# Score and value products in a new order over the array's quadrants, query evictions shared with ScalarE, and a new order at the end of the last token group

### What is the reference?

```python
def reference(x, ctx_1024, mask, ...):
    # x, ctx_1024: (32, 64, 128) float32; one decoder layer
    x = layernorm(x + conv(x))           # u = LN(x); y = causal long convolution of u by FFT, plus u * D
    x = layernorm(x + xattn(x, ctx))     # cross attention: 16 heads of 64, causal, softmax, @ Wo + bo
    x = layernorm(x + ffn(x))            # router: 6 of 32 experts out of 4 of 8 groups, relu(x up)^2 down,
    return x                             #         plus a shared expert of width 256

def xattn(q_seq, kv_seq):
    q = (q_seq @ Wq + bq).reshape(32, 64, 16, 64)
    k, v = split(kv_seq @ Wkv + bkv)     # the same shape each
    scores = einsum('bqhd,bkhd->bhqk', q, k) / 8
    scores = where(key padded, -inf, scores); scores = where(causal, scores, -inf)
    return einsum('bhqk,bkhd->bqhd', softmax(scores), v).reshape(32, 64, 1024) @ Wo + bo
```

### Which lines change?

1. The 32 score products of a step (64x64 each) ran batch entry by batch entry, with array rows and columns of head parity: two of the four 64x64 quadrants in turn. Now they go in an order in which four neighbours use four quadrants; even heads go to PSUM bank 2 and odd heads to bank 3. The 32 products of attention and values run in an order that takes both row halves and both column halves in turn. Each block raises one semaphore at its end instead of one per batch entry.
2. VectorE adds the mask of both banks in one instruction of 1024 elements instead of two of 512.
3. The second and fourth query blocks (`queries(3)`, `queries(7)`) are evicted by ScalarE as two activations with a bias each. The first and third stay with VectorE.
4. The transpose of `x2` of a tile, its two ScalarE copies and its GpSimd rest move to the next step, behind the first query projection or the first half of the values, except for the last tiles. GpSimd's subtraction of the row maximum now goes before the rest of the weights' rounding.
5. In the last group of the experts: the up product of unit 17 goes ahead of the rest of unit 16; the rest of the rounding of the last two units is done by VectorE instead of GpSimd; the addition of `x2` is split in two halves (in all groups), and the transposes follow it by halves; the second half goes to another PSUM bank and is normalised by VectorE, while ScalarE normalises the first.

```diff
             def unit(g, c):                                     # GpSimd
+                if (g, c) in DVE_LOWS:                      # ((NG - 1, NC - 2), (NG - 1, NC - 1))
+                    return
...
             def step(q, s):                                 # GpSimd
...
-                weights_of(n, 0, weights_rest)
-                weights_of(n, 1, weights_rest)
+                x2_rest(n - LAGS - 1)
                 if t.live:
...
                     tt(m, m, over(st[:, 0, :], [P, H, S], 2), ALU.subtract).then_inc(pool_sub, 1)
-                if t3.live:
-
-                    pool.wait_ge(act_x2t, t3.n(2, 2))
-                    tt(x2t_lo[:, t3.cols(P)], x2t[:, t3.cols(P)], f32(x2t_hi[:, t3.cols(P)]), ALU.subtract).then_inc(pool_x2lo, 1)
+                weights_of(n, 0, weights_rest)
+                weights_of(n, 1, weights_rest)
+                if n >= NT - 1:
+                    x2_rest(n - LAGS)
...
             def step(q, s):                                 # ScalarE
+                def queries(k):
+
+                    act.wait_ge(pe_z, t.n(HP // 2, k + 1))
+                    for i in range(2):
+                        last = activation(qt[:, k - 1 + i, :], bank(k % 4)[:, i * 2 * P:(i + 1) * 2 * P], ACT.Identity, bias=bq_t[:, k - 1 + i:k + i])
+                    last.then_inc(act_zq, 1)
...
                 if t.live and s % 2 == 0:
                     keys(0)
+                x2_rounded(n - LAGS - 1)
+                if t.live and s % 2 == 0:
+                    keys(2)
+                    queries(3)
                 if t1.live:
...
                     activation(m, m, ACT.Exp).then_inc(act_exp, 1)
                 if t.live and s % 2 == 0:
-                    for k in range(2, HP, 2):
+                    for k in range(4, HP, 2):
                         keys(k)
+                    queries(7)
...
             def tail():                                     # ScalarE
...
-                final_norm(NG - 1, range(TPG))
+                final_norm(NG - 1, range(TPG // 2))
...
             def plus_x2(g):                                 # VectorE
 
                 dve.wait_ge(pe_down, g * NC + NC)
-                tt(y_sb, bank(DOWN), x2t[:, bass.ds(g * TG, TG)], ALU.add).then_inc(dve_y, 1)
+                for half in (slice(0, TG // 2), slice(TG // 2, TG)):
+                    tt(y_sb[:, half], bank(DOWN)[:, half], x2t[:, g * TG:(g + 1) * TG][:, half], ALU.add).then_inc(dve_y, 1)
...
             def tail():                                     # VectorE
+                for g, c in DVE_LOWS:
+                    dve.wait_ge(act_inhi, g * NC + (c + 1))
+                    dve.wait_ge(pe_down, g * NC + (c + 1 - 3))
+                    tt(in_lo[c % 3], inner_sl[c % IN_SLOTS], f32(in_hi[c % IN_SLOTS]), ALU.subtract).then_inc(dve_inlo, 1)
                 plus_x2(NG - 1)
                 final_stats(NG - 1, range(TPG))
+                dve.wait_ge(pool_fv, 2 * NG)
+                dve.wait_ge(out_stored, NG * 16)
+                g = NG - 1
+                for j in range(TPG // 2, TPG):
+                    ts(fin[:, j, :], bank(fin_bank(g, j))[:, j * P:(j + 1) * P], fmv[:, j, 0:1], frs[:, j:j + 1], ALU.subtract, ALU.mult).then_inc(dve_fin, 1)
...
                     some_routing(n, 1)                      # VectorE, step
-                    queries(3)
                     some_routing(n, 1)
                 if n == NT:
                     values()
+                if t.live and s % 2 == 0:
+                    queries(5)
                 if t1.live and s % 2 == 0:
                     sums()
-                if t.live and s % 2 == 0:
-                    queries(5)
-                    queries(7)
...
                     residual()
-                if n >= NT:
-                    some_routing(n, 1)
+                some_routing(n, 1)
                 if t3.live:
                     x2()
...
-                    for b in range(2):
-                        dve.wait_ge(pe_s, t.n(2, b + 1))
...
-                        tt(sm[t.slot][:, :, b, :], bank(2 + b).rearrange("p (h k) -> p h k", h=HP), over(mb, [P, HP, S], 1), ALU.add).then_inc(dve_masked, 1)
-                    dve.wait_ge(dve_masked, t.n(2, 2))
+                    dve.wait_ge(pe_s, t.n(1, 1))
+                    tt(sm[t.slot].rearrange("p c b k -> p c (b k)"), bank(2, 2).rearrange("p (c k) -> p c k", c=HP),
+                       over(maskb[:, 2 * n:2 * n + 2, :].rearrange("p b k -> p (b k)"), [P, HP, 2 * S], 1), ALU.add).then_inc(dve_masked, 1)
+                    dve.wait_ge(dve_masked, t.n(1, 1))
...
             def unit(g, c):                                 # TensorE
-                up(g, c)
+                if (g, c) != (NG - 1, NC - 1):
+                    up(g, c)
+                if (g, c) == (NG - 1, NC - 2):
+                    up(g, c + 1)
...
                             last.then_inc(pe_z, 1)          # TensorE, step
+                            if k == X2_BEHIND:              # 1
+                                x2_turned(n - LAGS - 1)
...
-                    for b in range(2):
-                        if s % 2:
-                            pe.wait_ge(dve_masked, t1.n(2, b + 1))
-                        if b and t2.live:
-                            pe.wait_ge(act_at, t2.n(1, 1))
-                            pe.wait_ge(dve_v, t2.n(2, 2))
+                    pe.wait_ge(dve_zq, n // 2 * 2 + 2)
+                    pe.wait_ge(act_zq, n // 2 * 2 + 2)
+                    if s % 2:
+                        pe.wait_ge(dve_masked, t1.n(1, 1))
+                    for i in range(2 * H):
+                        odd, side, b, four = (i + i // 2) % 2, i % 2, i // 4 % 2, i // 8
+                        rows, pair = slice(odd * DK, (odd + 1) * DK), 2 * four + side
                         tokens = slice(s % 2 * P + b * S, s % 2 * P + (b + 1) * S)
-                        for h in range(H):
-                            rows = slice(h % 2 * DK, (h % 2 + 1) * DK)
-                            last = mm(bank(2 + b)[(h % 2) * S:(h % 2 + 1) * S, (h // 2) * S:(h // 2 + 1) * S], qt[rows, h // 2, tokens], kt[rows, h // 2, tokens], start=True, stop=True)
-                        last.then_inc(pe_s, 1)
+                        last = mm(bank(2 + odd)[side * S:(side + 1) * S, (2 * four + b) * S:(2 * four + b + 1) * S], qt[rows, pair, tokens], kt[rows, pair, tokens], start=True, stop=True)
+                    last.then_inc(pe_s, 1)
                 if t2.live:
 
-                    if not t.live:
-                        pe.wait_ge(act_at, t2.n(1, 1))
-                        pe.wait_ge(dve_v, t2.n(2, 2))
-                    for b in range(2):
+                    pe.wait_ge(act_at, t2.n(1, 1))
+                    pe.wait_ge(dve_v, t2.n(2, 2))
+                    for i in range(2 * H):
+                        b, h = (i + i // 2) % 2, i // 4 * 2 + i % 2
                         keys = slice(b * S, (b + 1) * S)
-                        for h in range(H):
-                            last = mm(bank(4 + b)[(h % 2) * DK:(h % 2 + 1) * DK, (h // 2) * S:(h // 2 + 1) * S], v_sl[t2.two][keys, h, :], at[t2.two][keys, h, :], start=True, stop=True)
-                        last.then_inc(pe_o, 1)
-                if t3.live:
-
+                        last = mm(bank(4 + b)[(h % 2) * DK:(h % 2 + 1) * DK, (h // 2) * S:(h // 2 + 1) * S], v_sl[t2.two][keys, h, :], at[t2.two][keys, place(h), :], start=True, stop=True)
+                    last.then_inc(pe_o, 2)
+                if routed_at(n) is not None:
                     pe.wait_ge(dve_x2, t3.n(1, 1))
-                    if routed_at(n) is not None:
-                        logits(routed_at(n))
-                    tr(bank(7)[:, 2 * P:3 * P], x2_sl[t3.two][:, :], ident).then_inc(pe_x2t, 1)
+                    logits(routed_at(n))
+                if n >= NT - 1:
+                    x2_turned()
```

More of the change, by code:

```diff
@@ L234, in decoder @@
         act_whi_qk, pool_wqklo, act_bq, pe_x1t, act_x1hi, dve_x1lo = sems("act_whi_qk pool_wqklo act_bq pe_x1t act_x1hi dve_x1lo")
-        act_wvhi, pool_wvlo, dve_maskb, pe_ctxt, act_ctxt, pool_ctxlo, pe_z, act_z, dve_zq, pe_v = sems("act_wvhi pool_wvlo dve_maskb pe_ctxt act_ctxt pool_ctxlo pe_z act_z dve_zq pe_v")
+        act_wvhi, pool_wvlo, dve_maskb, pe_ctxt, act_ctxt, pool_ctxlo, pe_z, act_z, act_zq, dve_zq, pe_v = sems("act_wvhi pool_wvlo dve_maskb pe_ctxt act_ctxt pool_ctxlo pe_z act_z act_zq dve_zq pe_v")
         dve_v, pe_x2t, act_x2t, pool_x2lo, pe_at, act_at, pe_s, dve_masked, dve_max = sems("dve_v pe_x2t act_x2t pool_x2lo pe_at act_at pe_s dve_masked dve_max")
@@ L240, in decoder @@
         dve_inner, act_inhi, pool_inlo, pe_down, dve_y, pe_fin, dve_fmv, pool_fv, pool_frs, act_fin = sems("dve_inner act_inhi pool_inlo pe_down dve_y pe_fin dve_fmv pool_fv pool_frs act_fin")
+        pool_fnm, dve_fin, dve_inlo = sems("pool_fnm dve_fin dve_inlo")
         def some(count):
@@ L258, in decoder, with place @@
```

(76 more changed lines are left out.)

3 lines of the change are left out of this document (removed).

### Where does the old version spend its time?

The page is one execution under the profiler, slowest core; times in us unless marked ns, Lnnn a source line. Parts: engine busy times, 40 slices in busy tenths (PEclk is TensorE's granted clock), DMA queues, the critical chain, the costliest instruction groups (busy, mean ns, idle before and its releaser), DMA issues.

```text
span 387.1 us, 9136 instructions
## 1 busy us (share of the span) xinstructions
PE 339.8 (88%) x3621; PEld 271.2 (70%) x3621; DVE 304.9 (79%) x667; ACT 208.9 (54%) x393; POOL 222.9 (58%) x241
## 2 busy tenths in 40 slices
PE   0498977999999999899998998869988899999991
PEld 0224656899999899898898986636656577776760
DVE  3978787776677778896878869889999988978942
ACT  3354373543545444344252566556785686686661
POOL 0448276465726466155352665476766687897891
PEclk9999999999999999998999999899999999999997
DMA  3990040000000000000000000000000010010011
GB/s 77 324 264 15 2 125 2 15 2 15 4 2 15 2 15 3 2 3 2 2 4 0 3 3 2 2 0 0 1 3 0 1 30 0 0 29 0 2 29 27
DMA packets 11852, 9.91 MB, mean 26 GB/s; under 512 B 1401, under 2 KB 10402, under 8 KB 11810
## 3 DMA queue, kind: packets, MB, share of 16 engines
q1 hardware_dynamic: 11810, 9.33, 8.2%
HBM read 8.28 MB, written 1.05 MB: 24 GB/s over the span
## 4 chain that ended last, share of the span: by engine, by line
PE 47%; DVE 31%; POOL 10%; ACT 6%; issue 4%; DMA 1%; SPq 1%; DVEq 0%; ACTq 0%; POOLq 0%
PE psum L1063 6%; PE psum L1065 5%; PE psum L1064 5%; PE psum L1325 4%; DVE cst L975 3%; POOL att_a L501 3%; PE psum L1174 3%; PE psum L1175 3%; PE psum L1176 3%; PE psum L1284 3%; PE psum L1335 3%; DVE att_d L920 3%; PE psum L1198 2%; PE psum L1082 2%; DVE v L969 2%
## 5 line engine op out<-in xcount | busy, mean ns | idle before, releaser
L461 POOL TENSOR_TENSOR parts<-nat,parts 128x512 fp32r<-128x512 f32 x48 | 61.8, 1297 | 19.6 <-ACT parts L620 15.8
L1063 PE MATMUL psum<-parts 128*128 128x256 f32 (+1 forms) x160 | 51.9, 324 | 7.1 <-ACT att_d L628 3.5
L1064 PE MATMUL psum<-parts 128*128 128x256 f32 (+1 forms) x160 | 49.5, 309 | 0.0
L1065 PE MATMUL psum<-parts 128*128 128x256 f32 (+1 forms) x160 | 49.4, 309 | 0.0
L598 ACT ACTIVATE att_d<-psum 128x512 f32<-128x512 f32 x61 | 36.4, 597 | 22.3 <-PE psum L1065 21.4
L484 POOL TENSOR_TENSOR lnst<-lnst,eps 128x1 f32<-128x1 f32 x16 | 3.1, 192 | 78.7 <-DVE lnst L996 78.7
L1174 PE MATMUL psum<-parts 128*128 128x512 f32 x72 | 39.0, 542 | 2.9 <-DVE att_d L896 1.9
L920 DVE TENSOR_TENSOR att_d<-psum,att_d 128x512 f32<-128x512 f32 x53 | 36.5, 689 | 6.0 <-ACT att_d L598 5.4
L501 POOL TENSOR_TENSOR att_a<-att_a,cst 128x1024 f32<-128x1024 f32 x16 | 30.5, 1906 | 18.1 <-DVE cst L1041 17.9
L1063 PEld LDWEIGHTS psum<-parts 128*128 128x128 f32 x160 | 31.6, 197 | 10.9 <-ACT att_d L628 4.1
L1063 PE MATMUL psum<-x2t_hi,parts 128*128 128x512 f32 x72 | 31.7, 440 | 6.5 <-DVE nat L934 2.7
(11 more groups left out here) (201 smaller groups left out, 872.6 us busy)
## 6 DMA issues: line engine op xcount, KB each, us to landing
x_sb<-x SPq DMA_DIRECT2D x4, 256.0 KB, 6.1
ctx<-ctx SPq DMA_DIRECT2D x16, 64.0 KB, 2.0
out<-att_d SPq DMA_DIRECT2D x4, 256.0 KB, 2.7
att_a<-L_xattn_Wq SPq DMA_DIRECT2D x1, 512.0 KB
att_a<-L_xattn_Wkv SPq DMA_DIRECT2D x1, 512.0 KB
att_c<-L_xattn_Wkv SPq DMA_DIRECT2D x1, 512.0 KB, 6.6
bv_b<-L_xattn_bkv SPq DMA_DIRECT2D x1, 512.0 KB, 7.8
wo_sb<-L_xattn_Wo SPq DMA_DIRECT2D x1, 512.0 KB, 9.2
```

Source lines behind the costliest of these rows:

```text
L461: tt(in_lo[c % 3], inner_sl[c % IN_SLOTS], f32(in_hi[c % IN_SLOTS]), ALU.subtract).then_inc(pool_inlo, 1)
L1063: mm(out, w[0], v[0], start=True, stop=False)
L1064: mm(out, w[1], v[0], start=False, stop=False)
L1065: return mm(out, w[0], v[1], start=False, stop=True)
```

### How fast was the old version?

| | before |
|---|---|
| median of 3 runs | 392.12 us (389.08 to 392.41) |
| profiled execution | 389.15 us, span of its instructions 387.1 us |
| TensorE matmul busy | 339.8 us, 88% of the span |
| VectorE busy | 304.9 us, 79% |
| GpSimd busy | 222.9 us, 58% |
| ScalarE busy | 208.9 us, 54% |
| mean granted TensorE clock | 0.984 of full speed |
| chain that ended last, by engine | TensorE 47%, VectorE 31%, GpSimd 10%, ScalarE 6% |

### Faster or slower?

The kernel now needs 3.3% less time.

| | before | after |
|---|---|---|
| median | 390.73 us (389.08 to 392.41, 4 runs) | 378.15 us (377.24 to 378.35, 4 runs) |
| ratio to before, 95% interval | | 0.9673 [0.9617, 0.973] |
| profiled execution, span | 389.15, 387.1 us | 377.24, 375.2 us |
| mean granted TensorE clock | 0.984 | 0.966 |

The kernel is faster by 12.6 us, inside the range of 365 to 387. The kernel before took between 389.0 and 394.3 us in all its timings, so a difference from it is uncertain by a few us. The page after: busy time by engine, the granted clock in 40 slices, and the chain that ended last.

What follows compares the result with a forecast made beforehand. The prediction took TensorE to bound the attention pipeline, less so with the router; 392.1 us less 15 us from the attention and 2.5 us from the tail gave 374.6 us, between 365 and 387.

Steps and rivals of the forecast that it cites:

- the largest term of the forecast: Attention pipeline: 15 us, about half of the 33 us saved on TensorE by rotating 64x64 products over four quadrants.
- what had been put at nothing: Attention: two query evictions moved to ScalarE and the later residual transpose, given no us of their own.
- the 64x64 products go twice as fast when four neighbours use four quadrants: Attention scores and values: rotating over four quadrants halves the 31 to 34 ns spacing, 2.07 us less a step.
- the 33 us forecast: Attention on TensorE: 2.07 us less a step from faster score and value products, over 16 steps.
- TensorE bounds the attention pipeline, and less so once the router's work joins: Attention: TensorE busy 23.96 of 24 us in an early pair of steps, 23.78 of 25 in a late one.
- about half of the 33 us, 15 us, reaches the end by way of the quadrants: Attention: 15 us of TensorE's saving shortens the kernel; the softmax chain across steps and VectorE's load limit the rest.
- 19 us of a pair: Attention with the router: VectorE would hold 19 us of a pair of steps that TensorE needs for 20.
- moving two query blocks to ScalarE only helps those 15 us arrive, with nothing added for it: Attention: two of four query evictions leave VectorE, 2 x 0.67 us a pair, with no separate gain counted.
- the later residual transpose adds nothing of its own: Attention: moving the transpose later only helps the 15 us arrive, with no separate gain counted.
- the tail gives 2.5 us: End of the last expert group: moved subtractions, shared normalisations and a halved last addition save 2.5 us in all.
- Its three terms: Tail: subtractions on VectorE 1.5 us, last four normalisations shared between two engines 0.70 us, last addition halved 0.3 us.
- The way to no gain: Attention: weight loads set 31 ns, ScalarE's evictions delay projections 0.4 us a pair; about 392.5 us; within 1% had 0.09.

### Why was the prediction right on the time, and where its reasons missed?

The kernel went from 390.7 to 378.15 us, 12.6 us faster; 17.5 us had been forecast. The main cause of the measured outcome: VectorE no longer evicts half of the query blocks behind a row sum that waits for the exponential. With all four query blocks on VectorE again, two of them behind the row sum, the kernel took 384.95 us beside 376.22 us for the changed kernel in the same series, 8.7 us more (5.0 us between the two profiled executions, whose attention stages differ by 5.4). Two moves are in this, two blocks given to ScalarE and one put ahead of the row sum, and they were not separated. The other parts, each undone alone: the order of `x2`, the router and GpSimd 5.1 us (381.34), the four quadrants 2.8 us against the changed kernel's first timing and 4.8 against its second (380.99). The end of the last group gave 2.2 us by the trace. The parts overlap and don't add up from the kernel before: there TensorE waited just 2.1 us for queries on VectorE between 60 and 220 us, against 6.5 us in the changed kernel with the queries put back. That the time came out inside the range is in part luck: the largest term of the forecast came in much smaller, and what had been put at nothing made up for it.

- **That the 64x64 products go twice as fast when four neighbours use four quadrants** held nearly: a block of 64 instructions takes 1.16 us instead of 2.17 and 1.97, 18 ns an instruction instead of 34 and 31, with each still lasting 220 ns. The Trainium skill, "TensorEngine Tiling (Array Packing)", section Tiling Modes, says the array splits into four independent tiles of 64x64. The trace agrees with that: going from two quadrants to four nearly halves the block. The blocks' 1.8 us a step, 29 us in all, are close to the 33 us forecast; of TensorE's busy time as a whole the order alone took 23.9 us (335.8 against 311.9, both without GpSimd's subtraction).
- **That TensorE bounds the attention pipeline, and less so once the router's work joins,** held for an early pair of steps in the kernel before: between the row maxima of steps 4 and 6 it was busy in 23.32 of 23.32 us. It missed in what follows from it. The odd step of the pair, without projections, was held at 9.40 us by the chain maximum, subtraction, exponential, row sum, residual, `x2`, mask, and TensorE's own need there was about 8.9 us, as the kernel without the subtraction and with two quadrants showed. Work taken from TensorE moved that step only to 9.33 us, and the pair from 23.3 to 21.4. Late in the pipeline it moved nothing: from step 9 on the steps took the same within 0.03 us with four quadrants as with two, but for step 12, where a stretch at half clock made the kernel with four slower by 0.9 us.
- **That about half of the 33 us, 15 us, reaches the end by way of the quadrants** is the term that was mis-sized. The whole attention stage gave 11.1 us, and putting two quadrants back took only 2.0 to 3.3 us of it. The quadrants without the other parts brought the kernel to 386.94 us, a ratio of 0.985 [0.977, 0.992] to the kernel before, where the whole change has 0.967. With GpSimd's 1.9 us subtraction left out of the chain the same order of products was worth 19.2 us (379.0 against 359.79): the gain was there and stood behind another limit. The prediction had named this chain, and priced it as busy time of VectorE (19 us of a pair) instead of as a latency that closes on itself. With the router VectorE was busy for 21.4 of the 23.8 us of steps 13 and 14, more than those 19.
- **That moving two query blocks to ScalarE only helps those 15 us arrive, with nothing added for it** missed: together with the third block's place ahead of the row sum it was the largest part, 8.7 us. It works by way of TensorE's waits for PSUM banks whose queries stand behind the row sum: 6.5 us in eight waits between 60 and 220 us with the queries on VectorE, none in the changed kernel.
- **That the later residual transpose adds nothing of its own** missed too, though not by this part alone: with it and the orders of GpSimd and the router put back the kernel took 381.34 us instead of 376.22, and TensorE's waits for `x2` between 60 and 220 us went from 7.3 to 14.6 us.
- **That the tail gives 2.5 us** held: the last group's 24.1 + 8.2 us became 22.8 + 7.4, 2.2 us less. Its three terms were not measured apart.
- **The way to no gain, that weight loads set the 31 ns and ScalarE's six evictions hold the projections up,** did not occur: 18 ns, and the steps with projections fell from 13.6 and 13.9 to 11.8 and 12.1 us ahead of the router. TensorE's waits for evictions on ScalarE between 60 and 220 us fell from 3.5 to 1.0 us; one of ScalarE's key evictions had been moved ahead of its exponential as well, which no run undid.
- **The clock** was not in the prediction. TensorE now waits more and was granted 0.966 of full speed instead of 0.984: (1 - 0.966) x 375.2 x 2 = 25.5 us at 1.2 GHz instead of 12.4. The second expert group shows a price of it. It took 34.3 us with a stretch of 3.4 us at half clock in it, in both executions profiled, and 32.9 before, without one. With all queries on VectorE, where the group is that of the changed kernel but has no such stretch, it took 32.9 as well, so the addition in two halves is not the cause. In single steps of the attention a stretch cost nothing (step 10, 14.46 us with one, 14.47 without) up to 2.1 us (step 12, 13.5 us without, 14.40 with 3.4 us at half clock, 15.65 with 6.8 us). An attempt to keep the clock up, by issuing the products twice in five waiting steps, took 380.95 us instead of 376.22, with 3.4 us at half clock in the attention instead of 6.8, but in another step. What the clock takes of the gain as a whole is not settled.

### What carries over to other kernels?

In a software pipeline over several engines, mark each turn by one instruction (here the row maximum) and look at the intervals: a number that repeats to 0.01 us is a chain that closes on itself, even where another engine is busy throughout beside it. Here TensorE was, and its own need was just under the chain. Find both limits before pricing either: with GpSimd's subtraction in the chain the faster products gained 2.8 us (380.99 to 378.15), leaving the subtraction out with the slower products 2.0 us (to 379.0), and both together 21.2 us (to 359.79). And look what an in-order engine waits for ahead of an eviction that another engine needs: three query evictions moved from their places gained 8.7 us over eight pairs of steps, 1.1 us a pair, though VectorE was 80% busy and not full.

### What did the runs show of the hardware?

- A block of 64 instructions for 64x64 float32 products, each lasting 220 ns, takes 1.16 us in four quadrants in turn, 18 ns an instruction, and 30 to 34 ns an instruction in two (diagonal, or side by side on the same rows). Less the last one's 220 ns that is an estimated (1.16 - 0.22)/63 = 15 ns from start to start.
- TensorE's clock fell to half behind waits of about 2 us and less. In the kernel after it fell at 144 us, behind one wait of 2.05 us and one of 0.80, and at 168 us behind waits of 1.14 and 1.80 us with work in between. In the second execution of the same kernel the first of these stretches did not occur, though the waits before it were 2.10 and 0.80 us at the same place. The number of such stretches up to the last row maximum was one before, three after, none with two quadrants and five with the quadrants alone.
